# The gate and up products of the first expert layer, computed transposed from copied stationary tiles

### What does this kernel compute?

```python
logits = x @ gate_w
top_v, top_i = jax.lax.top_k(logits, K)                  # K = 2 of E = 8
top_p = jax.nn.softmax(top_v, axis=-1)
g = jnp.einsum('th,ehi->tei', x, Wg)                     # h = 256, i = 704
u = jnp.einsum('th,ehi->tei', x, Wu)
d = jnp.einsum('tei,eih->teh', jax.nn.silu(g) * u, Wd)
expert_out = jnp.einsum('te,teh->th', combine, d)
shared = jax.nn.silu(x @ Sg) * (x @ Su) @ Sd             # width 352
return (expert_out + shared).reshape(b, s, h)
```

### Which lines change?

The gate and up products of a block are computed with the weights as the stationary side, 128 columns of the expert at a time, and the input block as the moving side. The hidden block then comes out with its columns on the partitions, as the down product wants it, and `turn_h` with its six transposes and two copies is gone. Of the 1408 gate and up columns 11 pieces are made; the sixth piece holds the last 64 columns of gate and of up, and the host orders the weights accordingly. The pieces are not used from BIG: VectorE copies them first to tiles of their own, 7 pieces (1792 elements on each partition) to UPW0, which exists once, and 4 pieces (1024 elements) to UPW1, which exists twice. So VectorE reads the expert's number as well. PSUM holds the results of two blocks in turn. The tiles of the shared expert take the same form, 3 pieces each for gate and up, straight from WS.

```diff
+        UPW = [[alloc(one, f"UPW{m}{k}", [P, 2, (7 - 3 * m) * P]) for k in range(m + 1)] for m in range(2)]
...
+        def weights(n, m):
+            kind, i = items[n] if n < len(items) else ("s", 0)
+            if kind == "b":
+                if m == 1:
+                    for t in t_w if i == 0 else ():
+                        dve.wait(t)
+                    dve(lambda e: copy_regs.__setitem__(i, e.value_load(TAB[0:1, i:i + 1], min_val=0, max_val=E0 - 1)),
+                        Z["tab"], sig=False)
+                lo, hi = ((0, 7 * P), (7 * P, 11 * P))[m]
+                R[n]["wc%d" % m] = dve(lambda e: e.tensor_copy(
+                    UPW[m][n % (m + 1)][:], BIG[:, bass.ds(copy_regs[i], 1), 0:4 * I0].rearrange(
+                        "p e (k c) -> p (e k) c", k=2)[:, :, lo:hi]), r(n - m - 1, "up%d" % m))
...
-            for m in range(2):
-                for h in range(halves):
-                    for k in range(2):
-                        a = (2 * m + k) * width + h * 352
-                        R[n]["up%d" % m] = pe(lambda e, m=m, h=h, k=k, a=a: e.matmul(
-                            PB[:, 2 * m + h, 0:352], XT[:, n % 2, k, :], wsl(a, a + 352),
-                            start=(k == 0), stop=(k == 1)),
-                            R[n]["xt"], t_wsh, r(n - 1, "sg") if m == 0 else r(n - 1, "h"))
...
+                o = PB[:, 3 * (n % 2):3 * (n % 2) + 3, :].rearrange("p b c -> p (b c)")
+                free = r(n - 2, "h")
+                for m in range(2):
+                    for c in range(7 - 3 * m):
+                        to = (c + 8 * m) * P
+                        for k in range(2):
+                            R[n]["up%d" % m] = pe(lambda e, m=m, c=c, k=k, to=to: e.matmul(
+                                o[:, to:to + P], UPW[m][n % (m + 1)][:, k, c * P:(c + 1) * P], XT[:, n % 2, k, :],
+                                start=(k == 0), stop=(k == 1)), R[n]["xt"], R[n]["wc%d" % m], free)
+                weights(n + 1, 0)
+                act(lambda e: e.activation(SGB[:, 0:5 * P], o[:, 0:5 * P], ACT.Silu), R[n]["up0"], r(n - 1, "h"))
+                R[n]["sg"] = act(lambda e: e.activation(SGB[P - IR:P, 5 * P:6 * P], o[0:IR, 5 * P:6 * P], ACT.Silu))
+                dve(lambda e: e.tensor_tensor(HB[P - IR:P, n % 2, 5 * P:6 * P], SGB[P - IR:P, 5 * P:6 * P],
+                                              o[P - IR:P, 5 * P:6 * P], ALU.mult), R[n]["sg"], r(n - 2, "dn"), t_h0)
+                dve(lambda e: e.tensor_tensor(HB[:, n % 2, 4 * P:5 * P], SGB[:, 4 * P:5 * P], o[:, 6 * P:7 * P], ALU.mult))
+                R[n]["h"] = dve(lambda e: e.tensor_tensor(HB[:, n % 2, 0:4 * P], SGB[:, 0:4 * P], o[:, 8 * P:12 * P],
+                                                          ALU.mult), R[n]["up1"])
...
-        def turn_h(n):
-            kind, i = items[n]
-            nch = 6 if kind == "b" else 3
-            for j in range(nch):
-                m = 96 if n > LB and j == 2 else P
-                R[n]["th"] = pe(lambda e, j=j, m=m: e.transpose(PB[0:m, 4 + j // 4, (j % 4) * P:(j % 4 + 1) * P],
-                                                                HB[:, n % 2, j * P:j * P + m], ident),
-                                R[n]["h"], r(n - 1, "hta"), r(n - 1, "htb"))
...
-                R[n]["dn"] = pe(lambda e, j=j, m=m: e.matmul(PB[:, 7, 0:D], HTB[0:m, j * P:(j + 1) * P],
+                R[n]["dn"] = pe(lambda e, j=j, m=m: e.matmul(PB[:, 7, 0:D], HB[0:m, n % 2, j * P:(j + 1) * P],
...
-            if n >= 1:
-                turn_h(n - 1)
             if n + 1 < N:
                 turn_x(n + 1)
                 target(n + 1)
+                weights(n + 1, 1)
```

More of the change, by code:

```diff
@@ L23 @@
 E0, I0, IS0 = 8, 704, 352
+IR = 64
 E1 = 32
@@ L700, in build @@
         XS = WK[:, 1536:1536 + 3 * RW0].rearrange("p (a d) -> p a d", a=3)
-        SGB = WK[:, 2316:2316 + 704]
+        SGB = WK[:, 512:512 + 768]
         HB = WK[:, 3020:3020 + 1536].rearrange("p (a c) -> p a c", a=2)
@@ L706, in build @@
         YS = WK[:, 0:512].rearrange("p (a d) -> p a d", a=2)
-        HTB = WK[:, 512:512 + 768]
-        for lo, hi in ((352, 384), (704, 768)):
-            t_h0 = pool(lambda e, lo=lo, hi=hi: e.memset(HB[:, :, lo:hi], 0.0), t_att, TK[NT - 1]["va"])
+        t_h0 = pool(lambda e: e.memset(HB[0:IR, :, 5 * P:6 * P], 0.0), t_att, TK[NT - 1]["va"])
         items = ([("s", i) for i in range(EARLY)] + [("b", i) for i in range(NBLK)]
@@ L758, in up @@
                    Z["tab"], sig=False)
-                def wsl(a, b):
-                    return BIG[:, bass.ds(regs[i], 1), a:b].rearrange("p e c -> p (e c)")
-                width, halves = I0, 2
-            else:
-                def wsl(a, b):
-                    return WS[:, a:b]
-                width, halves = IS0, 1
-            for m in range(2):
-                for h in range(halves):
-                    for k in range(2):
-                        a = (2 * m + k) * width + h * 352
-                        R[n]["up%d" % m] = pe(lambda e, m=m, h=h, k=k, a=a: e.matmul(
-                            PB[:, 2 * m + h, 0:352], XT[:, n % 2, k, :], wsl(a, a + 352),
-                            start=(k == 0), stop=(k == 1)),
-                            R[n]["xt"], t_wsh, r(n - 1, "sg") if m == 0 else r(n - 1, "h"))
@@ L775, in up @@
[L775 to L781, removed]
@@ new lines, in up @@
+                R[n]["h"] = dve(lambda e: e.tensor_tensor(HB[:, n % 2, 0:4 * P], SGB[:, 0:4 * P], o[:, 8 * P:12 * P],
+                                                          ALU.mult), R[n]["up1"])
+            else:
+                late = n > LB
+                bg, bu = (0, 2) if late else (3 * (n % 2), 3 * (n % 2) + 1)
+                for m, b in enumerate((bg, bu)):
+                    for c in range(3):
+                        w = min(P, IS0 - c * P)
+                        for k in range(2):
+                            a = (2 * m + k) * IS0 + c * P
+                            R[n]["up%d" % m] = pe(lambda e, k=k, a=a, w=w, b=b, c=c: e.matmul(
+                                PB[0:w, b, c * P:(c + 1) * P], WS[:, a:a + w], XT[:, n % 2, k, :],
+                                start=(k == 0), stop=(k == 1)), R[n]["xt"], t_wsh, r(n - 1 if late else n - 2, "h"))
+                w = IS0 - 2 * P
+                weights(n + 1, 0)
+                act(lambda e: e.activation(SGB[:, 0:2 * P], PB[:, bg, 0:2 * P], ACT.Silu), R[n]["up0"], r(n - 1, "h"))
+                R[n]["sg"] = act(lambda e: e.activation(SGB[0:w, 2 * P:3 * P], PB[0:w, bg, 2 * P:3 * P], ACT.Silu))
+                dve(lambda e: e.tensor_tensor(HB[:, n % 2, 0:2 * P], SGB[:, 0:2 * P], PB[:, bu, 0:2 * P], ALU.mult),
+                    R[n]["sg"], R[n]["up1"], r(n - 2, "dn"))
+                R[n]["h"] = dve(lambda e: e.tensor_tensor(HB[0:w, n % 2, 2 * P:3 * P], SGB[0:w, 2 * P:3 * P],
+                                                          PB[0:w, bu, 2 * P:3 * P], ALU.mult))
@@ L808, in down @@
             for j in range(nch):
-                m = 96 if n > LB and j == 2 else P
-                R[n]["dn"] = pe(lambda e, j=j, m=m: e.matmul(PB[:, 7, 0:D], HTB[0:m, j * P:(j + 1) * P],
+                m = IS0 - 2 * P if kind == "s" and j == 2 else P
+                R[n]["dn"] = pe(lambda e, j=j, m=m: e.matmul(PB[:, 7, 0:D], HB[0:m, n % 2, j * P:(j + 1) * P],
                                                         wsl(base + j * D, base + (j + 1) * D)[0:m, :],
                                                         start=(j == 0), stop=(j == nch - 1)),
-                                R[n]["hta"], r(n, "htb"), r(n - 1, "y"))
+                                R[n]["h"], r(n - 1, "y"))
             if kind == "s":
@@ L823, in build @@
         s_y2 = [sem(f"s_y{i}") for i in range(2)]
-        regs = {}
+        regs, copy_regs = {}, {}
         N = len(items)
@@ L1242, in build @@
             BK.clear()
-            BK.update({1: (R[LB]["sg"],), 3: (R[LB]["h"],)})
+            BK.update({1: (R[LB]["h"],), 3: (R[LB]["h"],)})
             t_win = load("win", 1, WIN[:], winT, sp)
@@ L1306, in build @@
         ahead = begin(0, iter(()))
-        for t in (R[N - 1]["sg"], R[N - 1]["h"], R[N - 1]["hta"], R[N - 1]["xt"], R[N - 1]["y"], *BK[1], *BK[3]):
+        for t in (R[N - 1]["sg"], R[N - 1]["h"], R[N - 1]["xt"], R[N - 1]["y"], *BK[1], *BK[3]):
             pe.wait(t)
@@ L1624, in weights_l0 @@
     d = np.asarray(i["L0_ffn_Wd"])
-    d = np.concatenate([d, np.zeros((E0, 6 * P - I0, D), np.float32)], 1).reshape(E0, 6, P, D)
-    w = [rows(np.asarray(i["L0_ffn_Wg"])), rows(np.asarray(i["L0_ffn_Wu"])), d.transpose(0, 2, 1, 3).reshape(E0, P, -1)]
+    d = np.concatenate([d[:, 0:5 * P], np.zeros((E0, P - IR, D), np.float32), d[:, 5 * P:]], 1).reshape(E0, 6, P, D)
+    g, u = (np.asarray(i["L0_ffn_W" + n]) for n in "gu")
+    w = [rows(np.concatenate([g, u[..., 5 * P:], u[..., 4 * P:5 * P], u[..., 0:4 * P]], -1)),
+         d.transpose(0, 2, 1, 3).reshape(E0, P, -1)]
```

### What did one profiled run look like?

How to read it: one execution, slowest core, us unless ns; L and a number is a source line. 1 busy time by engine, 2 the same in 40 slices (tenths; PEclk the granted TensorE clock), 3 DMA queues, 4 the chain that set the end, 5 groups by cost and what they waited for, 6 DMA issues and landing times. The chain is left out here.

```text
span 860.6 us, 12316 instructions
## 1 busy us (share of the span) xinstructions
PE 753.0 (87%) x3717; PEld 583.4 (68%) x3717; DVE 417.0 (48%) x1567; ACT 291.9 (34%) x626; POOL 308.9 (36%) x329
## 2 busy tenths in 40 slices
PE   2998998999999999999998967988784399998886
PEld 1777786767777777777776745656553388887774
DVE  3998875222232332322322255888640155557654
ACT  1554533221211211212111232334421166666550
POOL 1332323730110111101100100277777377777670
PEclk9997887999999999999999996889998599999999
DMA  9970027442434334333340083476533577789968
GB/s 270 418 225 1 1 92 317 155 142 77 119 90 120 94 112 122 94 111 115 93 135 30 19 238 107 121 243 216 180 121 122 173 214 237 220 259 332 318 207 317
DMA packets 74360, 141.57 MB, mean 165 GB/s; under 512 B 8821, under 2 KB 53834, under 8 KB 72946
## 3 DMA queue, kind: packets, MB, share of 16 engines
q1 hardware_dynamic: 59980, 100.26, 37.7%
q0 software_dynamic: 13344, 38.68, 12.1%
q10 hardware_dynamic: 958, 1.66, 0.7%
HBM read 93.34 MB, written 66.89 MB: 186 GB/s over the span
## 5 line engine op out<-in xcount | busy, mean ns | idle before, releaser
L771 PE MATMUL PB<-BIG,XT 128*128 x576 | 176.6, 460 | 1.2 <-ACT XT L736 1.2
L771 PEld LDWEIGHTS PB<-BIG,XT 128*128 128x128 f32 x576 | 106.6, 190 | 54.9 <-issue 1.6
L819 POOL DMA_INDIRECT sorted_y<-WK x36 | 34.6, 962 | 279.6 <-DVE WK L817 279.6
L778 DVE TENSOR_TENSOR WK<-WK,PB 128x704 f32<-128x704 f32 (+1 forms) x52 | 40.3, 775 | 174.1 <-PE PB L771 173.7
L1200 POOL DMA_INDIRECT rows_in<-XR,MB x96 | 93.8, 978 | 84.9 <-DVE MB L1197 55.9
L792 ACT ACTIVATE WK<-PB 128x512 f32<-128x512 f32 (+1 forms) x52 | 29.4, 564 | 215.4 <-PE PB L788 215.4
L810 PE MATMUL PB<-BIG,WK 128*128 x432 | 99.1, 379 | 0.0
L810 PEld LDWEIGHTS PB<-BIG,WK 128*128 128x128 f32 x432 | 82.1, 190 | 16.9
L1450 PE MATMUL PB<-XTB,WK 128*128 128x128 f32 x456 | 64.0, 284 | 7.6 <-DVE WK L1443 6.2
L1473 POOL DMA_INDIRECT rows_out<-WS,MB x58 | 56.9, 981 | 32.5 <-ACT WS L1469 13.5
L1464 PE MATMUL PB<-W1E,WK 128*128 x228 | 61.5, 392 | 4.7 <-issue 4.5
(11 more groups left out here) (270 smaller groups left out, 1281.6 us busy)
## 6 DMA issues: line engine op xcount, KB each, us to landing
rows_in<-in_consts SPq DMA_DIRECT2D x32, 600.0 KB, 4.8
R<-rows_in SPq DMA_DIRECT2D x58, 300.0 KB, 3.7
BIG<-in_w SPq DMA_DIRECT2D x4, 2176.0 KB, 19.8
W1E<-in_w SPq DMA_DIRECT2D x32, 256.0 KB, 3.2
BIG<-in_w SPq DMA_DIRECT2D x1, 6528.0 KB, 18.3
sorted_x<-BIG SPq DMA_DIRECT2D x1, 5070.0 KB, 41.8
WK<-sorted_x SPq DMA_DIRECT2D x36, 130.0 KB, 2.2
XR<-rows_out SPq DMA_DIRECT2D x6, 768.0 KB, 7.4
```

The source lines that it names most:

```text
L771: R[n]["up%d" % m] = pe(lambda e, m=m, h=h, k=k, a=a: e.matmul(PB[:, 2 * m + h, 0:352], XT[:, n % 2, k, :], wsl(a, a + 352), start=(k == 0 ...
L778: R[n]["h"] = dve(lambda e: e.tensor_tensor(HB[:, n % 2, 0:352 * halves].rearrange("p (a c) -> p a c", a=halves), SGB[:, 0:352 * halves].r ...
L819: R[n]["ys"] = pool.dma(lambda e: e.indirect_dma_start(out=DY, out_offset=bass.IndirectOffsetOnAxis(ap=DEST[:, i:i + 1], axis=0), in_=YS[: ...
```

### How long did it take before?

| what | value |
|---|---|
| median of 3 timed runs | 863.18 us (862.58 to 863.64) |
| the profiled execution's own time | 862.39 us, span 860.6 us |
| busy over the span | PE 87%, PEld 68%, DVE 48%, ACT 34%, POOL 36% |
| blocks executed (outputs written by L819) | 36 |
| stretch 180 to 200 us | PE busy 18.05 us, DVE 6.20 us |
| stretch 200 to 300 us (blocks) | PE busy 100.00 us (439 matmul records), PEld 74.77, DVE 29.71, ACT 19.62, POOL 11.54; granted clock 1.00 |
| stretch 300 to 400 us (blocks) | PE busy 100.00 us (439 records), DVE 29.64, granted clock 1.00 |

### What was predicted before the run?

TensorE's issue time was taken to bound the blocks: 863.2 us, less 15.5 over 36 blocks (8.19 to 7.76 us each), plus 3 at the first block, is 850.7, put at 849 us for faster long runs; range 838 to 862 us.

### What happened to the run time?

Run time went down by 1.5%.

The changed kernel takes 849.62 us (median of 4 runs, 847.84 to 853.27) against 863.41 us for the kernel before (median of 4 runs): a ratio of 0.9849, 95% interval [0.9807, 0.9891]. The profiled execution took 853.27 us, the slowest of the four, with a span of 851.4 us.

What follows compares the result with a forecast made beforehand.

Steps and rivals of the forecast that it cites:

- The sum: Whole kernel: 863.2 us, less 15.5 us over 36 blocks, plus 3 us once, is 850.7 us; forecast 849 us.
- pure stream rate: Long runs of gate and up records might come closer to this rate, taking some more off 850.7 us; forecast 849 us.
- A shared tile: Shared expert's tiles: about even, eight records and three transposes (2.69 us) becoming 24 records (2.70 us).
- VectorE's share: In the blocks: two added copies take 3.0 to 3.4 us, VectorE's work comes to about 5.7 us, under the block's 7.76.
- The first block: Ahead of its products: copies start only once all weights have landed, in series, about 3 us more, once.
- Weight loads hidden: Gate and up products: 112.5 ns a record of 128 moving columns with weight loads hidden, so 44 take 4.95 us.
- The strongest way to slower: 44 records in a row paced by weight loads: 137 ns each, block 8.84 us, kernel about 889 us; slower given 0.11.

### Why was the prediction right, and which of its steps were not?

**The main cause of the gain: six transposes a block left the engine that sets the pace, and the smaller gate and up pieces cost it hardly anything more.** In the blocks TensorE is busy for 100.00 of 100 us before and after, so a block costs what TensorE issues. It went from 8.20 to 7.72 us, and the kernel from 863.41 to 849.62 us. With the transposes alone (and their two copies) taken out of the kernel before, a block took 7.54 us and the kernel 25.5 us less (20.7 to 30.3). The remaining 0.17 to 0.18 us is the price of 44 records in 4.91 us where sixteen took 4.74 us. Over 36 blocks 0.48 us would be 17.3 us; the traces of before and after show 15.6 us, because behind the wait at the one place where the engines choose by the number of blocks, the changed kernel's 44 records ran 1.7 us slower (6.80 us against 5.08), the granted clock being 0.50 between 447 and 449 us. Before, in the one execution profiled, it was 1.00 there. Every other kernel of this study, one of the old form among them, also shows such a drop there, so it isn't laid to the new form; what sets it off was not tried.

**The sum.** A block of 8.19 us was to become 7.76 us; the traces have 8.20 and 7.72. 15.5 us off the blocks was forecast, and without a working some 1.7 us more, should long runs of records come closer to a pure stream rate. From block to block the gain was 0.48 us, 17.3 us in all, so both terms came out in size; but the record went from 112.5 only to 111.6 ns, and halving the stream did not shorten it (see below), so the reason given for the second is not borne out. A shared tile was to stay even: 4.21 us before, 4.18 us after (144.63 to 148.81 us). That the total came within 1 us of 849 us owes something to luck. Two errors cancel: the first block's wait was overstated by 1.5 us, and the granted clock's 1.7 us was not foreseen. And the measured gain is itself known only as 9.4 to 16.7 us.

**VectorE's share: right in what followed, wrong in size.** The prediction took the copies at 3.0 to 3.4 us a block, by scaling a 256-element copy of 309 ns. They take 0.69 and 1.10 us, 1.79 us together. From 1024 to 1792 elements the time grows by 401 ns for 768 elements, 0.52 ns each; what is left is a fixed part, by these two points about 160 ns (an estimate), which scaling multiplied. VectorE's work came to 54.85 us in 100 us, 4.2 us a block, where 5.7 was forecast. For hiding them it didn't matter: with each copy made twice VectorE was busy 76.66 of 100 us and the block still took 7.72 us, and with no copies at all a block took 7.72 us too and the 36 blocks 282.57 us against 282.25. The Trainium skill, "VectorE: DVE Perf Modes", section "Mode 2×_2P — use both read ports for one tensor", says that an operation with one source, with source and destination in SBUF, streams two halves of it at once. The trace agrees: the copy's 0.52 ns an element is half of what the product of two tensors, one of them in PSUM, takes, which goes from 288 ns for 128 elements to 688 ns for 512, 1.04 ns each.

**The first block: right mechanism, half the size.** That the copies would stand in series ahead of the first block's products was forecast at 3 us. The copies started at 193.94 us and the products at 195.69 us. From the first shared tile to the first block the kernel took 1.5 us longer than before, and 1.6 us longer than with the copies left out. The mis-sized term is the same copy time.

**"Weight loads hidden": this step was wrong, though its number was right.** The prediction took a record to cost its moving columns, with the load of its stationary columns hidden behind them. The 112.5 ns a record was read from eight records of the same form and held (111.6 ns over 44). But with 64 moving columns in place of 128 a record still took 110.5 ns, a block still 7.72 us, and the kernel 851.21 us, the same ratio of 0.9849 to the kernel before. So a time that does not shrink with the stream lies under it, and at 128 columns it is already as long as the whole record. That this is the weight load, which filled 95 of 100 us in both kernels, is the likely reading; no run changed the load alone. The kernel before showed this already: four records of the router's products, with only 8 moving columns, start at 100.74 us and the next group at 101.15 us, 103 ns each. The Trainium skill, "TensorE: Matmul & The Clock Gate", section "LDWEIGHTS (loading the stationary operand)", gives a load's time by its columns; an estimate by its formula is 107 ns for 128 columns. The measured 110.5 ns agrees within 4%.

**The strongest way to slower,** that 44 records in a row are paced by their weight loads and the kernel takes about 889 us, named the likely limit with a wrong price: 137 ns a record, from the busy time of a group divided by its records. That busy time holds the tail of the pipeline at the end of each short run: eight records that issue in 0.90 us show as 1.06 us, 133 ns each. In a run of 44 the tail comes once.

### What carries over to other kernels?

Where TensorE is busy without a gap, turn the product so that its result comes out as the next product wants it: the transposes leave the pace-setting engine in full, and copies on an engine with slack cost only where nothing runs ahead of them, here once, 1.6 us. Price the new pieces by the interval from the start of one run to the start of the next, never by busy time over records, and count them by stationary tiles: in float32 products with 128 stationary columns, 64 moving columns instead of 128 bought nothing, and 8 of them only about 9 of 111.6 ns a record. Ask also what a faster stretch meets next: the early tiles, made 4 us faster by leaving out the transposes alone, waited those 4 us for the sorted rows.

### What did the runs show of the hardware that I had not expected?

The granted clock fell to 0.50, the lower of its two levels (1.2 GHz of 2.4), for some microseconds after TensorE had stood idle for 3 to 5 us amid full work, but not each time. In the changed kernel, around the wait where the engines choose by the number of blocks, and behind the shared tiles (stretch; length; busy of PE, PEld, DVE, ACT, POOL; granted clock; DMA share; GB/s):

```profile
438.00:441.60 3.60, 3.60 (x22) 2.96 (x20) 1.69 (x4) 0.27 (x1) 0.00 (x0) 1.00 0.97 256
444.60:447.00 2.40, 2.09 (x14) 1.89 (x15) 0.25 (x1) 0.38 (x1) 0.00 (x0) 0.89 0.05 10
447.00:449.00 2.00, 2.00 (x11) 2.00 (x11) 0.00 (x0) 0.00 (x0) 0.00 (x0) 0.50 0.00 0
449.00:452.00 3.00, 3.00 (x25) 3.00 (x25) 1.46 (x3) 0.97 (x2) 0.00 (x0) 0.85 0.00 0
...
500.00:504.00 4.00, 2.46 (x6) 1.38 (x5) 0.42 (x1) 1.19 (x3) 0.00 (x0) 0.50 0.95 350
```

TensorE had waited 3.02 us and 0.27 us more; the drop cost 1.7 us. After waits of 4.37 and 5.11 us at the first block, in the kernels with doubled copies and without transposes, it cost 1.4 and 2.3 us. After 2.71 us at the same place the changed kernel's 44 records took 5.18 us instead of 5.08, and in the kernel before, where the engines choose by the number of blocks, sixteen took 5.00 us instead of 4.90 after 3.44 us of waiting. The changed kernel has a second such drop behind the shared tiles: after a wait of 3.89 us for VectorE the last six down records took 2.90 us instead of 1.46, at a granted clock of 0.50. So one wait of a few microseconds can cost up to half as much again beyond its own length. Two things stay open: which waits do it, and why it lasted longer in the kernel with 64 moving columns (44 records in 8.96 us after a wait of 3.54 us).
